# Second attention of a two-layer block: no one-column write after the division, and the maximum over the key halves one operation later

**Profile.** One profiled execution on the slowest core, in us unless ns is written; L12 is line 12 of the kernel. 1 busy time (PEld: TensorE's weight loads), 2 busy tenths in 40 slices (PEclk: granted clock), 3 DMA queues, 4 the chain that ended last, 5 costly groups with the idle time before them and its releaser, 6 DMA issues.

```text
span 1735.0 us, 24501 instructions
## 1 busy us (share of the span) xinstructions
PE 1435.2 (83%) x7305; PEld 622.0 (36%) x7306; DVE 1063.0 (61%) x2606; ACT 951.6 (55%) x1253; POOL 338.4 (20%) x463
## 2 busy tenths in 40 slices
PE   4776499999989998999999998999999872008992
PEld 2555355555556651222222222222222141005661
DVE  3432566565433328899999998999999166002224
ACT  1342376666645440587777777777787930004551
POOL 3001200010054430000000000000000042673552
PEclk9996699999989995799999999999999985558996
DMA  9500000000012332000000000000000010112215
GB/s 289 130 1 1 0 1 1 2 0 1 1 37 80 84 91 73 1 19 19 19 19 20 19 20 21 19 20 20 19 1 1 1 48 1 45 42 67 68 41 162
DMA packets 57859, 65.28 MB, mean 38 GB/s; under 512 B 8168, under 2 KB 45694, under 8 KB 57351
## 3 DMA queue, kind: packets, MB, share of 16 engines
q1 hardware_dynamic: 53383, 56.27, 11.5%
q0 software_dynamic: 4352, 7.50, 1.5%
HBM read 32.81 MB, written 32.19 MB: 37 GB/s over the span
## 4 chain that ended last, share of the span: by engine, by line
PE 48%; DVE 30%; issue 10%; POOL 6%; ACT 3%; DMA 2%; DVEq 1%; SPq 0%; POOLq 0%; ACTq 0%
DVE m L1683 22%; PE banks L1004 5%; PE banks L1163 5%; PE banks L1121 5%; PE banks L1072 4%; PE banks L1301 3%; PE banks L1309 3%; POOL slot_rows L614 3%; PE banks L871 3%; PE banks L872 3%; PE banks L873 3%; PE banks L889 2%; PE banks L865 2%; PE banks L1150 2%; PE banks L1027 1%
## 5 line engine op out<-in xcount | busy, mean ns | idle before, releaser
L1683 DVE TENSOR_REDUCE m<-banks 128x1 f32<-128x512 f32 x1024 | 634.3, 682 | 42.4 <-PE banks L1121 37.7
L781 ACT ACTIVATE shared<-banks 128x1024 f32<-128x1024 f32 x512 | 498.3, 1022 | 137.2 <-PE banks L1150 135.7
L1121 PE MATMUL banks<-shared 48*128 48x512 bf16 x1024 | 351.4, 404 | 25.8 <-DMA shared<-k_parts 8.1
L1150 PE MATMUL banks<-shared 51*128 51x512 bf16 x1024 | 267.3, 385 | 7.8 <-ACT shared L781 3.5
L1163 PE MATMUL banks<-shared,v_unit 128*9 128x512 f32 x2048 | 269.4, 598 | 0.9 <-ACT shared L781 0.5
L1121 PEld LDWEIGHTS banks<-shared 48*128 48x128 bf16 x1024 | 84.6, 94 | 435.2 <-DVE m L1683 408.7
L853 ACT ACTIVATE shared<-banks,ffn_b 128x360 f32<-128x360 f32 x96 | 53.8, 560 | 183.6 <-PE banks L1301 182.5
L1004 PE MATMUL banks<-shared,moe_w 128*128 128x512 f32 x288 | 146.7, 592 | 0.0
L1567 DVE TENSOR_TENSOR shared<-shared,banks 128x512 f32<-128x512 f32 x128 | 87.9, 687 | 93.7 <-ACT shared L712 75.3
L703 ACT ACTIVATE shared<-banks 128x512 f32<-128x512 f32 x144 | 85.8, 596 | 88.8 <-PE banks L873 88.8
L871 PE MATMUL banks<-part,up_lo 128*128 128x512 f32 x144 | 105.9, 736 | 0.0
(11 more groups left out here) (248 smaller groups left out, 1958.2 us busy)
## 6 DMA issues: line engine op xcount, KB each, us to landing
q_parts<-shared SPq DMA_DIRECT2D x48, 128.0 KB, 2.3
k_parts<-shared SPq DMA_DIRECT2D x48, 128.0 KB, 2.3
shared<-q_parts SPq DMA_DIRECT2D x64, 96.0 KB, 2.5
shared<-k_parts SPq DMA_DIRECT2D x64, 96.0 KB, 2.6
slot_rows<-far_row SPq DMA_DIRECT2D x1, 4455.0 KB, 37.2
shared<-slot_rows SPq DMA_DIRECT2D x8, 556.9 KB, 4.8
token_rows<-zero_row SPq DMA_DIRECT2D x1, 4096.0 KB, 48.0
shared<-token_rows SPq DMA_DIRECT2D x16, 256.0 KB, 5.9
```

Of the source, the lines that this page charges most:

```text
L781: act.activation(PB[:, (s % 4) * 2 * BLK:(s % 4 + 1) * 2 * BLK], bank(pair_of_banks, 2), ACT.Exp, scale=SCALE1).then_inc(M["d_read"], 1)
L1121: pe.matmul(bank(MAXBANKS[which]), QS[rows, q0:q0 + P], KS[rows, k0:k0 + BLK], start=True, stop=True)\
L1150: last = pe.matmul(bank(first + hh), KS[rows, k0:k0 + P], QM[rows, q0:q0 + BLK], start=True, stop=True)
L1683: dve.tensor_reduce(m_2[:, col:col + 1], bank(MAXBANKS[which]), AX_X, ALU.max).then_inc(M["d_maxread"], 1)
```

**Starting point.**

| what | value |
|---|---|
| time, median of 3 runs (lowest to highest) | 1734.24 us (1734.02 to 1736.17) |
| profiled execution: its time, its span | 1736.74 us, 1735.0 us |
| busy over the span: TensorE, VectorE, ScalarE, GpSimd | 1435.2, 1063.0, 951.6, 338.4 us |
| busy from 740 to 780 us, in the attention: TensorE, VectorE, ScalarE, GpSimd | 39.05, 38.32, 32.75, 3.21 of 40 us |
| the same from 1300 to 1340 us | 39.13, 38.29, 32.05, 3.21 of 40 us |
| maximum over a piece of 128 x 512 on VectorE (L1683), whole kernel | 1024 times, 634.3 us, 682 ns each |
| join of the key halves (L1690), division (L1695, L1698), one-column write (L1702), from 760 to 1480 us | 178; 248 and 291; 59 ns each |

**Reference program.**

```python
q = split_heads(_mlp(x, q_w1, q_b1, q_w2, q_b2))
k = split_heads(_mlp(x, k_w1, k_b1, k_w2, k_b2))
v = split_heads(_mlp(x, v_w1, v_b1, v_w2, v_b2))
attn = jnp.einsum('bhqd,bhkd->bhqk', q, k) * scale
attn = jax.nn.softmax(attn, axis=-1)
out = jnp.einsum('bhqk,bhkd->bhqd', attn, v)
out = out.transpose(0, 2, 1, 3).reshape(Bx, Nx, C)
return out @ proj_w + proj_b
```

**Change tried.** The write of one column behind each division goes, with its wait for the division and its semaphore; whoever waited for it waits for the count that the division itself raises. The join of the key halves stands behind the next unit's or half's first maximum, not behind the half's own last one, so that the count for which it waits is that of the operation before the one just issued. For the first and the last unit the second join stays where it was.

```diff
-        o_done = sb("o_done", 1)
...
-            pool.wait_ge(M["d_onorm"], NB * NG * 2)
+            pool.wait_ge(M["d_maxread"], sums_at(NB * NG - 1, 1) + 1)
...
             def sums_out(u, qh):
                 act.wait_ge(M["d_pv"], u * (STEPS // 2) + BT * (qh + 1))
-                act.wait_ge(M["d_onorm"], u * 2 + qh)
+                if qh or not (isinstance(u, int) and u == 0):
+                    act.wait_ge(M["d_maxread"], sums_at(u if qh else u - 1, 1 - qh) + 1)
...
+            def join_maxima(u, pair, n):
+                halves = m_2[:, pair * 32:(pair + 1) * 32].rearrange("p (h t k) -> p t h k", h=2, k=2)
+                n3 = m_n[:, pair * BT * 2:(pair + 1) * BT * 2].rearrange("p (t h) -> p t h", h=2)
+                dve.wait_ge(M["d_maxread"], n)
+                if not (isinstance(u, int) and u == 0):
+                    dve.wait_ge(M["d_nm3"], (u - 1) * 2 + pair + 1)
+                dve.tensor_tensor(n3, halves[:, :, :, 0], halves[:, :, :, 1], ALU.max).then_inc(M["d_nmax"], 1)
+
             def reduce_item(u, i, n, which):
...
                 dve.tensor_reduce(m_2[:, col:col + 1], bank(MAXBANKS[which]), AX_X, ALU.max).then_inc(M["d_maxread"], 1)
-                if i % 32 == 31:
-                    halves = m_2[:, pair * 32:(pair + 1) * 32].rearrange("p (h t k) -> p t h k", h=2, k=2)
-                    n3 = m_n[:, pair * BT * 2:(pair + 1) * BT * 2].rearrange("p (t h) -> p t h", h=2)
-                    dve.wait_ge(M["d_maxread"], n + 1)
-                    if not (isinstance(u, int) and u == 0):
-                        dve.wait_ge(M["d_nm3"], (u - 1) * 2 + pair + 1)
-                    dve.tensor_tensor(n3, halves[:, :, :, 0], halves[:, :, :, 1], ALU.max).then_inc(M["d_nmax"], 1)
+                if i == 32:
+                    join_maxima(u, 0, n)
+                if i == 0 and not (isinstance(u, int) and u <= 1):
+                    join_maxima(u - 1, 1, n)
+                if i == 63 and isinstance(u, int) and u in (0, NB * NG - 1):
+                    join_maxima(u, 1, n + 1)
...
                                  ALU.mult).then_inc(M["d_maxread"], 1)
-                dve.wait_ge(M["d_maxread"], sums_at(u, qh) + 1)
-                dve.memset(o_done[:, :], 0.0).then_inc(M["d_onorm"], 1)
...
-            dve.wait_ge(M["d_onorm"], NB * NG * 2)
+            dve.wait_ge(M["d_maxread"], sums_at(NB * NG - 1, 1) + 1)
```

More of the change, by code:

```diff
@@ L267, in adaln_two_layers @@
             c_vturned c_v9 d_vunit
-            d_maxfill d_maxread d_nmax d_nstep d_nm3 d_fill d_read d_pv d_osb d_orec d_onorm
+            d_maxfill d_maxread d_nmax d_nstep d_nm3 d_fill d_read d_pv d_osb d_orec
             mod_rows_mm mod_rows filled
@@ L1224, in _ @@
             sums_turn(NB * NG - 1, 1, sums_at(NB * NG - 1, 1) % 3)
-            pe.wait_ge(M["d_onorm"], NB * NG * 2)
+            pe.wait_ge(M["d_maxread"], sums_at(NB * NG - 1, 1) + 1)
             pe.wait_ge(M["ld_ffn"], 64)
```

**Outcome.** The kernel needs nearly the same time, 0.43% less.

The kernel took 1726.6 us (median of 5 runs, 1726.2 to 1728.6) against 1734.24 us before. The ratio is 0.9957, with a 95% interval from 0.9943 to 0.9972: faster by 0.4%. The profiled execution took 1728.6 us, with a span of 1726.9 us.

The account below looks back on a forecast made before the run. VectorE was taken to pace the attention; the write's 0.13 to 0.21 us and the join's 0.14 to 0.22 make 0.27 to 0.43 us per half unit, over 30 expected 10 us: 1724.5 us, between 1721 and 1730.5.

Parts of the forecast that it names:

- VectorE sets the pace, and a cut between the division and TensorE's turn of the maxima shortens the half unit.: Attention: what leaves VectorE's queue between a division and TensorE's next turn shortens the 21.6 us half unit, if TensorE follows.
- VectorE's 0.60 us wait behind TensorE's turn of the maxima stays.: Attention half unit: VectorE's one wait, ahead of the last 17 maxima, stays 0.60 us; TensorE's ten matmuls hold it.
- GpSimd's parts stay in time with the join one maximum later.: Join and GpSimd's five operations move back 0.6 us; covered, as they end at 980.65 us and the turn starts at 983.05.
- the way to a slower kernel: GpSimd's parts come late for the turn, TensorE stands, 0.3 us lost in each of 30 half units: 1743 us; slower 0.02.
- TensorE, with little slack ahead of the turn, takes back a part of the cut.: Ahead of the turn in the attention: TensorE's small slack makes the saving a little less than the middle, 0.33 us.
- The cut is 0.27 to 0.43 us in each of 30 half units, 0.33 us or 10 us in all.: Both savings on VectorE together, per 21.6 us half unit; 8 to 13 us over 30, expected 10 us.
- The shares of the two parts, 0.13 to 0.21 us for the write and 0.14 to 0.22 for the join.: Per half unit: next maximum directly behind the division saves 0.13 to 0.21 us; join one maximum later, 0.14 to 0.22.
- the 8 to 13 us that the sum allowed: Attention: both savings together, 0.27 to 0.43 us, over 30 half units give 8 to 13 us.

**Why the prediction was nearly right, and which term was off.**

The change makes the kernel faster because VectorE paces the attention and twice in a half unit stood still for its own last result: behind the last maximum, ahead of the join, and behind the division's product, ahead of the one-column write that signals its end to the other engines. With those two waits no longer in its way, the half unit (32 maxima with one join and one division) fell from 21.27 to 21.09 us in the batches outside the loop and from 21.59 to 21.20 us in the loop over the two middle batches. With the join alone moved it was 21.15 and 21.35 us, with the write, its wait and its signal alone dropped 21.22 and 21.45 us: the join's place is about two thirds of the gain, the write with its wait a third. It is VectorE's wait that counts and not the write or the earlier signal to the other engines: with the wait alone put back behind the product, and nothing else, the half unit was 21.15 and 21.35 us, as with write, wait and signal all put back. Over the 28 half units the traces give 7.5 us less; the medians of the two kernels differ by 7.6 us.

- *VectorE sets the pace, and a cut between the division and TensorE's turn of the maxima shortens the half unit.* Right. The stretch from product to turn fell from 7.80 to 7.41 us, all of the half unit's 0.39 us.
- *VectorE's 0.60 us wait behind TensorE's turn of the maxima stays.* Right: 0.60 us before, after and in each kernel with a part of the change.
- *GpSimd's parts stay in time with the join one maximum later.* Right: 1.78 us are left of 2.40. So the way to a slower kernel, parts late for the turn, did not come about.
- *TensorE, with little slack ahead of the turn, takes back a part of the cut.* Wrong: the savings of the two parts taken alone add up to 0.17 of 0.18 us outside the loop and to 0.38 of 0.39 us in it, so nothing was taken back.
- *The cut is 0.27 to 0.43 us in each of 30 half units, 0.33 us or 10 us in all.* This term was mis-sized. It was read from one half unit, one of the loop, and there it held: 0.39 us. But 12 half units lie outside the loop, and they gave 0.18 us, since the same two waits cost less than half there; and only 28 half units are of these kinds, not 30; the three behind them took the same time as before. 12 x 0.18 + 15 x 0.39 us is 8.0 us; the half unit in which the loop turns to its second pass was 0.54 us longer in that trace, within the spread of the six kernels traced, 25.15 to 27.01 us. Measured: 7.6 us, just under the 8 to 13 us that the sum allowed, and 1726.6 us for a forecast of 1724.5.
- *The shares of the two parts, 0.13 to 0.21 us for the write and 0.14 to 0.22 for the join.* Off for the join: in the loop it was worth 0.24 to 0.25 us, more than forecast, and the write with its wait 0.14 to 0.15 us, at the low end. Outside the loop both were below: 0.12 to 0.13 us and 0.05 to 0.06 us. Of the 0.21 us by which the gap behind the product shrank, 0.07 were overlap of records: the five maxima behind it then took 3.15 us, with the write put back 3.08.

What made the loop's waits dearer was shown by writing out VectorE's loop in the kernel before: its half units fell from 21.59 to 21.28 us, though nothing of the change was made and the other engines kept their loops. What in the loop makes a wait dearer, the register instructions that work out its count or the form of the wait, stays open.

The Trainium skill, in "VectorE: DVE Perf Modes", section "The DRAIN you can't avoid", reports a chain of copies in which a semaphore after each cost nothing extra. This case differs, as a wait for such a semaphore did cost time: with the wait alone put back behind the product, no write, the half unit rose from 21.09 to 21.15 us outside the loop and from 21.20 to 21.35 us in it. The same section of the Trainium skill says that a next operation that is not held starts earlier. With that the trace agrees for an operation without a wait in front: outside the loop the maximum started 0.24 us after the product began, before the product's 0.29 us were over. With wait and write in between it started after 0.33 us.

**What to carry to other kernels.**

On an engine that paces a stage, a wait for the result of its own last operation can cost time that no busy row shows, here 0.05 to 0.25 us a half unit for each of the two: put one independent operation between the two, or let the consumers wait for a count that is raised anyway. Before a saving read from one place is multiplied, look at one place of each kind, in a loop and outside: here the same edit was worth 0.39 and 0.18 us. A gap between records does not say what closing it brings: in the loop the gap behind the product shrank by 0.21 us and brought 0.15, while the gap of 0.14 us ahead of the join brought 0.24. The length from one repeat of the pattern to the next is the measure.

**What was not expected of the hardware.**

- Behind the division's product the wait costs and the write does not: with wait and write, and with the wait alone, the half unit was 21.15 us outside the loop and 21.35 us in it; with neither it was 21.09 and 21.20 us.
- VectorE's own loop made its half unit longer: 21.59 us with the loop, 21.28 us with it written out, and the gaps behind the reciprocal, the product and the maxima then shrank from 0.39, 0.42 and 0.14 us to 0.28, 0.33 and 0.03 us.
- The half unit in which the loop turns to its second pass took 25 to 27 us in place of some 21. In the trace of the kernel before, TensorE's first matmuls behind that point stand after 3.40 us in which nothing that the profile shows was waited for; with the change it was 3.31 us. With VectorE's loop alone written out the half unit still took 25.15 us, so it does not take VectorE's loop. No run took this further apart.
